# Leaky ReLU moved from VectorE into ScalarE's bias add, with the passes written out, in a four-layer graph network

### Which function is being tuned?

```python
def _L3_gnn_ref(X, A, Wv, bv, aw, ab, Wk, bk):
    Xw = X @ Wv + bv
    sj = Xw @ aw[:d, 0]
    si = Xw @ aw[d:, 0]
    e = jax.nn.leaky_relu(sj[:, None, :] + si[:, :, None] + ab[0], negative_slope=0.2)
    alpha_matrix = A * jnp.exp(e)
    transition = alpha_matrix / (jnp.sum(alpha_matrix, axis=-1, keepdims=True) + 1e-12)
    H = 0; Xk = X
    for k in range(3):
        H = H + Xk @ Wk[k] + bk[k]
        Xk = jnp.einsum('bij,bjd->bid', transition, Xk)
    return jax.nn.relu(H)
x = _layernorm(x + _L0_gnn_ref(x, adj, W, b))       # adj @ (x W + b) / row sums
x = _layernorm(x + _L1_gnn_ref(x, adj, kernel))     # relu(adj @ x @ W), masked
x = _layernorm(x + _L2_gnn_ref(x, adj, kernel, bias))
x = _layernorm(x + _L3_gnn_ref(x, adj, Wv, bv, aw, ab, Wk, bk))
```

### What does the change do?

The op that adds the row's score computes parametric ReLU with slope 0.2 in place of Identity, and the VectorE op and its semaphore go; the exponential waits for the scores directly. The four engines' loops and the DMA queue's loop over six passes become Python loops, so the passes are written out in the instruction stream. The four bias tensors are laid out 128 times in device memory by the host, where before the DMA read one row for all partitions. The load of layer 0's bias moves from ScalarE's queue to SyncE's, ahead of the first load of x.

```diff
@@ sync
             for g in range(SLOTS):
                 for load in (load_xT, load_adj):
                     load(g, 0, before=False)
+                if g == 1:
+                    sp.dma_start(b0_bc[:, :], b0).then_inc(b0_loaded, 16)
                 if g >= 1:
                     load_x(g - 1, 0, before=False)
...
-            sp.dma_start(ab_bc[:, :], ab.to_broadcast([P, 1])).then_inc(aw_loaded, 16)
+            sp.dma_start(ab_bc[:, :], ab).then_inc(aw_loaded, 16)
...
-            sp.dma_start(b2_bc[:, :], b2.to_broadcast([P, F])).then_inc(c_loaded, 16)
+            sp.dma_start(b2_bc[:, :], b2).then_inc(c_loaded, 16)
             for t in range(3):
-                sp.dma_start(bk_in[t], bk[:, t * F:(t + 1) * F].to_broadcast([P, F])).then_inc(c_loaded, 16)
+                sp.dma_start(bk_in[t], bk[t]).then_inc(c_loaded, 16)
...
-            with sp.Fori(0, GROUPS - 2) as k:
+            for k in range(GROUPS - 2):
                 iteration(k, 2)
@@ scalar (the loops of tensor, scalar, gpsimd and vector change in the same way)
             def logits(g, k):
                 act.wait_ge(s9_done, count(g, k))
                 for t in range(2):
-                    last = nc.scalar.activation(tmp[g][:, t * N:(t + 1) * N], ring[g][:, 0:N], ACT.Identity,
-                                                bias=wide(P0[g])[:, t, F:F + 1])
+                    last = nc.scalar.activation(tmp[g][:, t * N:(t + 1) * N], ring[g][:, 0:N], ACT.Prelu,
+                                                bias=wide(P0[g])[:, t, F:F + 1], alpha=0.2)
                 last.then_inc(s_ready, 1)
 
             def exp(g, k):
-                act.wait_ge(e_ready, count(g, k))
+                act.wait_ge(s_ready, count(g, k))
...
-            act.dma_start(b0_bc[:, :], b0.to_broadcast([P, F])).then_inc(b0_loaded, 16)
@@ vector (and the twelve calls of leaky in the pass orders)
-            def leaky(g, k):
-                dve.wait_ge(s_ready, count(g, k))
-                stt(tmp[g][:, :], tmp[g][:, :], 0.2, tmp[g][:, :], ALU.mult, ALU.max).then_inc(e_ready, 1)
@@ host
-        "ab": np.asarray(L3_gnn_ab).reshape(1, 1), "b0": np.asarray(L0_gnn_b).reshape(1, F),
-        "b2": np.asarray(L2_gnn_bias).reshape(1, F), "bk": np.asarray(L3_gnn_bk).reshape(1, 3 * F),
+        "ab": np.broadcast_to(np.asarray(L3_gnn_ab).reshape(1, 1), (P, 1)),
+        "b0": np.broadcast_to(np.asarray(L0_gnn_b).reshape(1, F), (P, F)),
+        "b2": np.broadcast_to(np.asarray(L2_gnn_bias).reshape(1, F), (P, F)),
+        "bk": np.broadcast_to(np.asarray(L3_gnn_bk).reshape(3, 1, F), (3, P, F)),
```

More of the change, by code:

```diff
@@ L143, in build @@
         P12_ready, Q_ready = sem("P12_ready"), sem("Q_ready")
-        s_ready, e_ready, ex_ready, al_ready = sem("s_ready"), sem("e_ready"), sem("ex_ready"), sem("al_ready")
+        s_ready, ex_ready, al_ready = sem("s_ready"), sem("ex_ready"), sem("al_ready")
         xT_hi_ready, xT_ready, first_xT_ready = sem("xT_hi_ready"), sem("xT_ready"), sem("first_xT_ready")
@@ L574, in _ @@
             first_iteration()
-            with pe.Fori(0, GROUPS - 2) as k:
+            for k in range(GROUPS - 2):
                 iteration(k)
@@ L918, in _ @@
             first_iteration()
-            with act.Fori(0, GROUPS - 2) as k:
+            for k in range(GROUPS - 2):
                 iteration(k)
@@ L1202, in _ @@
             first_iteration()
-            with pool.Fori(0, GROUPS - 2) as k:
+            for k in range(GROUPS - 2):
                 iteration(k)
@@ L1464, in iteration @@
                 statistics(0, 3, k + 1)
-                leaky(0, k)
                 variance_eps(0, 3, k + 1)
@@ L1471, in iteration @@
                 x1_lo(1, k + 1)
-                leaky(1, k)
                 mask_of_x1(0, k + 1)
@@ L1476, in iteration @@
                 x1_lo(2, k + 1)
-                leaky(2, k)
                 p2_lo(2, k)
@@ L1488, in iteration @@
                 statistics(1, 1, k + 1)
-                leaky(3, k)
                 variance_eps(1, 1, k + 1)
@@ L1671, in last_iterations @@
                 from_ring(2, x3T_hi_ready, k + 1, x3T_ready)
-                leaky(0, k + 1)
                 p2_lo(1, k + 1)
@@ L1678, in last_iterations @@
                 alpha_lo_part(0, k + 1)
-                leaky(1, k + 1)
                 p2_lo(2, k + 1)
                 p0(3, k + 1)
-                leaky(2, k + 1)
-                leaky(3, k + 1)
                 alpha_lo_part(1, k + 1)
@@ L1725, in _ @@
             first_iteration()
-            with dve.Fori(0, GROUPS - 2) as k:
+            for k in range(GROUPS - 2):
                 iteration(k)
```

### Where does the old version spend its time?

The page is one execution under the profiler, slowest core; times in us unless marked ns, Lnnn a source line. Parts: engine busy times, 40 slices in busy tenths (PEclk is TensorE's granted clock), DMA queues, the critical chain, the costliest instruction groups (busy, mean ns, idle before and its releaser), DMA issues.

```text
span 551.4 us, 12273 instructions
## 1 busy us (share of the span) xinstructions
PE 531.8 (96%) x4064; PEld 506.4 (92%) x4064; DVE 496.3 (90%) x1223; ACT 414.5 (75%) x927; POOL 460.9 (84%) x574
## 2 busy tenths in 40 slices
PE   6799999999999999999999999999999999999984
PEld 6798999999999999999999999999999998999873
DVE  4998989999899888999989998998989988899887
ACT  5488788687876878677876978868787687965665
POOL 4899898989988999889989899898998889582454
PEclk9999999999999999999999999999999999999998
DMA  7644012350032301332104401224004210100004
GB/s 286 215 159 135 0 40 74 101 171 19 19 122 87 133 19 38 121 108 95 38 19 152 142 29 38 78 93 171 19 19 126 83 59 2 59 20 2 0 1 152
DMA packets 25222, 44.73 MB, mean 81 GB/s; under 512 B 3184, under 2 KB 3824, under 8 KB 25200
## 3 DMA queue, kind: packets, MB, share of 16 engines
q1 hardware_dynamic: 24912, 44.05, 24.6%
q10 hardware_dynamic: 288, 0.39, 0.2%
HBM read 36.05 MB, written 8.39 MB: 81 GB/s over the span
## 4 chain that ended last, share of the span: by engine, by line
PE 83%; DVE 11%; issue 2%; DMA 1%; POOL 1%; ACT 1%; SPq 0%; POOLq 0%; DVEq 0%
PE pair L291 37%; PE ring L281 13%; PE ring L283 12%; PE ring L282 12%; PE ring L360 2%; PE pair L282 2%; PE pair L281 2%; PE pair L283 2%; DVE stats_ L1222 2%; PE ring L384 1%; DVE ring L1304 1%; DMA xT_in<-xT_dram 1%; DVE nod_lo L1262 1%; DVE X L1310 1%; DVE X L1334 1%
## 5 line engine op out<-in xcount | busy, mean ns | idle before, releaser
L666 ACT ACTIVATE X<-X,nmr_,rstd_ 128x256 f32<-128x256 f32 x190 | 102.4, 592 | 47.5 <-POOL nmr_ L963 47.4
L946 POOL TENSOR_TENSOR rstd_<-powin_,minus_half 128x2 f32<-128x2 f32 (+1 forms) x124 | 99.3, 804 | 33.0 <-DVE nmean_ L1230 33.0
L1222 DVE BATCH_NORM_STATS2 stats_<-X 128x6 f32<-128x512 f32 x128 | 89.9, 707 | 1.2
L281 PE MATMUL ring<-adj_hi,nod_lo 128*128 128x256 f32 x256 | 73.4, 287 | 2.7 <-DVE nod_lo L1257 1.6
L281 PE MATMUL ring<-W_hi,fea_lo 128*128 128x256 f32 x256 | 72.4, 283 | 0.6
L283 PE MATMUL ring<-adj_hi,nod_hi 128*128 128x256 f32 x256 | 71.3, 278 | 0.0
L282 PE MATMUL ring<-adj_lo,nod_hi 128*128 128x256 f32 x256 | 71.3, 278 | 0.0
L282 PE MATMUL ring<-W_lo,fea_hi 128*128 128x256 f32 x256 | 71.1, 278 | 0.0
L283 PE MATMUL ring<-W_hi,fea_hi 128*128 128x256 f32 x256 | 71.1, 278 | 0.0
L583 ACT ACTIVATE fea_hi<-ring 128x512 fp32r<-128x512 f32 x96 | 56.6, 591 | 18.3 <-PE ring L283 12.4
L1214 DVE TENSOR_TENSOR fea_lo<-ring,fea_hi 128x512 fp32r<-128x512 f32 x96 | 63.9, 683 | 5.7 <-ACT fea_hi L583 5.6
(11 more groups left out here) (124 smaller groups left out, 1904.0 us busy)
## 6 DMA issues: line engine op xcount, KB each, us to landing
adj_in<-adjT_dram SPq DMA_DIRECT2D x64, 256.0 KB, 2.9
xT_in<-xT_dram SPq DMA_DIRECT2D x32, 256.0 KB, 3.6
X<-x_dram SPq DMA_DIRECT2D x32, 256.0 KB, 2.6
out_dram<-X SPq DMA_DIRECT2D x32, 256.0 KB, 2.0
P<-wk_dram SPq DMA_DIRECT2D x3, 256.0 KB, 3.7
P<-w_dram SPq DMA_DIRECT2D x2, 256.0 KB, 5.5
X<-bk_dram SPq DMA_DIRECT2D x3, 128.0 KB, 5.6
P<-w_dram ACTq DMA_DIRECT2D x1, 256.0 KB, 3.9
```

The source lines that it names most:

```text
L281: mm(o, lhs(1, t, i), rhs(0, t), start=t == 0, stop=False)
L666: half = nc.scalar.activation(nodes(target)[:, t, :], nodes(source)[:, t, :], ACT.Identity, scale=rstd[l][g][:, t:t + 1], bias=nmr[l][g][: ...
L946: tt(rstd[l][g][:, 0:n], powin[l][g][:, 0:n], minus_half[:, 0:n], ALU.pow).then_inc(rstd_ready[l], 1)
L1222: nc.vector.bn_stats(stats[l][g][:, :], by_turns(x3(g, last) if l == 3 else X[l][g])).then_inc(st_ready[l], 1)
```

### How fast was the old version?

| | before |
|---|---|
| median of three runs | 553.63 us (552.85 to 553.96) |
| the profiled execution's own time | 553.32 us |
| its span in the trace | 551.4 us |
| TensorE matmul busy | 531.8 us (96%) |
| VectorE busy | 496.3 us (90%) |
| GpSimd busy | 460.9 us (84%) |
| ScalarE busy | 414.5 us (75%) |
| mean granted TensorE clock | 0.996 |

### Faster or slower?

The kernel now needs 2.4% more time.

| | before | after |
|---|---|---|
| median (of four executions) | 553.58 us | 566.63 us |
| ratio to before, 95% interval | | 1.0242 (1.023 to 1.0254) |
| span of the profiled execution | 551.4 us | 564.5 us |
| VectorE ops | 1223 | 1191 |

The account below looks back on a forecast made before the run. TensorE was taken to bound the middle, with only the ends able to change: -1.3 (tail ops) - 0.5 (freed slots) + 0.4 (start) = -1.4 us, giving 552.2 us, range 550.5 to 554.0.

Parts of the forecast that it names:

- Step 1: Middle, 204 to 271 us: TensorE sets the time, so removing four VectorE ops of about 0.7 us per pass returns almost nothing.
- Step 2: Loops and bias loads: no loop-branch gap to regain, same bytes landing; smaller losses possible from the longer instruction stream, unsized.
- Step 3: ScalarE's score op: parametric ReLU should cost what Identity with the same operands costs, 471 ns.
- The named way to a slower kernel: Exposed tail: if parametric ReLU and exponential share no table, 8 x 1.28 = 10.3 us more, about 562.6 us; given little.
- Step 4: Tail from 520 us: two leaky ops (0.60, 0.70 us) leave the chain, -1.3 us; freed VectorE slots ahead, perhaps -0.5.
- Step 5: Start: layer 0's bias load goes ahead of the first x load, so the first bias add could start 0.4 us later.

### Why was the prediction wrong?

The forecast was 552.2 us (1.4 us faster); measured were 566.63 us, 2.4% slower.

**The main cause.** Taking the leaky op off VectorE moved VectorE's and GpSimd's instructions against each other in each of the six middle passes. GpSimd's multiply, low parts and bias add now started 0.2 to 0.35 us ahead of VectorE ops that read SBUF, or ran beside them, and VectorE was held until they ended: ops of 0.15 us took 1.1 to 1.3 us, one of 0.68 took 1.40. That they were held is read from the ends: two such VectorE ops end within 0.03 us of the GpSimd op beside them. VectorE got 28.4 us of work less, but five unchanged groups took 23.3 us more, and the low parts came late to TensorE, which waited 10.3 + 3.6 us for them. A middle pass went from 65.45 to 68.04 us, 15.5 us in six; the start became 1.9 us shorter and the end 0.5. That this is the cause and not a companion is shown by three waits added to GpSimd alone, which let VectorE's op go first at three places with no work moved: 546.14 us instead of 566.63, and the held ops back at 0.68 and 0.19 us. Leaving the op out of the kernel before, with nothing else changed, gave the whole loss too (568.50 us). The shift has two parts, the earlier release of the exponential and VectorE's shorter sequence. With an almost empty VectorE op (0.06 us) at the old places to release the exponential, a pass took 67.10 us, so the release accounts for about 37% of the loss; the other part was not measured alone.

The Trainium skill states this rule (SBUF — State Buffer, "Who interferes with whom"): a VectorE instruction with two SBUF inputs contends with a GpSimd instruction that reads SBUF, a copy or tensor_scalar in its two-port mode with GpSimd in general, and the later one is blocked until the first is done; with at most one SBUF input outside that mode there is no contention. By that rule the trace agrees: the low parts from two SBUF inputs and small tensor_scalar ops (the variance and the mask) were held, and the low parts read from PSUM kept 681 ns beside 683. In which mode the small ops ran, no trace here shows. One pair does not fit: a GpSimd op on two values a partition (0.71 us) was running when an alpha low part started, and that took its usual 0.68 us.

**Step 1: in the middle TensorE sets the time, so taking VectorE work off beside it returns almost nothing and costs nothing.** This step failed; the sum had no term for the middle passes, and they cost 15.5 us. TensorE's 66.92 busy us of 67 were read rightly, but they did not make the pass safe from VectorE: VectorE and GpSimd were each 91% busy in the same stretch, both in a fixed order, and the kernel was as fast as it was because their ops happened to fit beside each other. The prediction asked only what the missing op would return, not what would start earlier because of it. (It took the op at 0.7 us; the mean was 0.89, 28.4 us for 32.) Nor was 65.45 us TensorE's own floor. With the three waits on GpSimd it made a pass in 64.60 us with the same matmuls, so about 0.85 us a pass of slack was hidden in its busy time.

**Step 2, next to no cost of the written-out passes and of the biases laid out.** Right. With the leaky op put back into the changed kernel a pass took 65.47 us; with only the op left out of the kernel before, loops and all, 68.03 us. Instruction loads rose from 22 to 58 packets (0.28 to 0.73 MB) without effect.

**Step 3, parametric ReLU costs what Identity costs, one table.** Right: 475 beside 471 ns, one table load. The named way to a slower kernel, eight more loads, did not happen; the kernel was slower by another way that the prediction had not priced. The Trainium skill says of two functions in one set that they need no switch (ScalarE activation tables: per-element evaluation and per-set limits, "What a function is on this engine"); this trace agrees.

**Step 4, 1.3 us off the chain in the tail and 0.5 ahead of it.** This failed too, and the sign held by luck. Everything behind the middle passes became about 0.5 us shorter (101.4 to 100.9 us), but not by the two ops: with the leaky op put back into the changed kernel, both stood on the chain again (0.60 and 0.70 us) and the part took 100.8 us. What that kernel lacked was a hold of the main cause's kind. Before, the last alpha low part on the chain took 1.80 us beside GpSimd's multiplies, which ended 0.55 us ahead of it; with the leaky op put back it took 0.69. In the changed kernel VectorE was less busy there (9.95 instead of 13.24 us in a 16 us stretch), and TensorE's products stood on the chain in its place. Half a microsecond is also no more than executions of one kernel differ by (552.85 to 553.96 us before).

**Step 5, the start 0.4 us later.** Wrong in sign. It became 1.9 us shorter: the first bias add began 1.0 us earlier and took 0.99 us instead of 1.79. The 0.8 us are the order of two ops again: before, a GpSimd low part of 1.28 us had begun 0.05 us ahead of the bias add; in the changed kernel it began 0.41 us behind it, and it was GpSimd's op that took longer, 1.74 us. For the earlier begin, the loads came sooner: the second load of transposed x, issued at 1.63 or 1.64 us, was 6.01 us on its way before and 4.64 us in the changed kernel with the leaky op put back. Before, a bias load issued at 1.56 us went ahead of it. Whether the queue, the place or the layout of the bias did this was not separated.

### What carries over to other kernels?

Before taking an op from VectorE, list what it releases and what will start earlier, above all on GpSimd, and look which VectorE ops with SBUF operands run there; with both engines 91% busy, the new order found no room here. The sign of it in this profile was unchanged groups whose mean grew while those that read PSUM kept theirs. The cure can be a wait that lets VectorE go first: here one was worth 3.9 us and three 20.5 us.

### What did the runs show of the hardware?

- A GpSimd op of 1.29 or 1.47 us held a VectorE op on two values a partition, started 0.20 or 0.25 us behind it, until it ended: 1.12 and 1.25 us instead of 0.15. The later of the two is the one held: a GpSimd low part started 0.36 us behind VectorE's took 1.38 us instead of 1.19.
- TensorE at 99.9% busy in the records (66.92 of 67 us) still had about 0.85 us of slack in a pass of 65.45 us. The mean of a matmul's record was 278 ns while they followed each other every 0.12 us on the chain, so the records overlap, and a gap shorter than the overlap hardly shows as idle time. One such gap can be seen: in a pass of before, the matmul ahead of a layer's first one started at 293.90 us and that one at 294.27, 0.37 us later; with the three waits on GpSimd the two starts lay 0.12 us apart. That the rest of the 0.85 us sat in such gaps is inferred.
